# First products of a perceptron placed beside an attention's last softmax, rows turned beside its last sums, and channel mixing begun in the recurrence's tail

### What is the reference?

```python
# block 0: recurrent time mixing, then channel mixing
x  = x + (groupnorm(scan(r, k, v, w)) * g) @ Wo.T
xn = layernorm(x); sx = shift(xn) - xn
rr = sigmoid((xn + sx * maa_r) @ Wr.T)                 # "receptance"
kk = square(relu((xn + sx * maa_k) @ Wk.T))            # "keys", squared
x  = x + rr * (kk @ Wv.T)                              # "values"
# block 1: two cross attentions to the context, then a perceptron of width 2048
x = x + attention1(layernorm(x), ctx)
x = x + attention2(layernorm(x), ctx)
x = x + gelu(layernorm(x) @ w_fc1 + b1) @ w_fc2 + b2
# block 2: the rows of x are latents that attend to context and latents; a second perceptron
# block 3: one more attention to the context
```

### Which lines change?

Three stretches are reordered; every product is still made once.

- Channel mixing: the mixed inputs of half 0 (receptance and keys) and the receptance products of batches 0 to 3 move into the recurrence's tail, with the splits of the weights fk and fv. New weight slots and tiles let these lie beside the recurrence's tiles. Behind the tail the order on TensorE is: keys of half 0, the norm's transposes of half 1 among the values of half 0, receptance of half 1, keys of half 1, values of half 1. The splits of the next attention's q and k weights go behind the rows of batches 1 and 3 on GpSimd.
- Second attention's end: the first four hidden products of the first perceptron (half 0, group 0) are issued among the last unit's transposes, attention and output product. TensorE no longer waits at the ends of stages 3 and 4.
- First perceptron's end: the transposes of the rows, which opened the latents' stage, are issued behind the last sums, one batch late, with their high and low parts.

```diff
 def pe_rwkv(k):                                     # the tail of half 1
     pe_out_chunks(k, 1, 2, range(C - 1))
+    pe_out_chunks(k, 1, 3, range(C - 1))
     pe_variance(k, 1, C - 1)
-    pe_out_chunks(k, 1, 3, range(C - 1))
+    pe.wait_ge(*k.outer_done[1, 63])
+    pe_receptance(k, 0)
     pe_spread_root(k, 1, C - 1)
+    pe_receptance(k, 1)
+    pe_receptance(k, 2)
     for i in range(HB):
         pe_out_chunks(k, 1, i, range(C - 1, C))
+    pe_receptance(k, 3)
...
 def dve_rwkv(k):
+    dve_xm(k, "r", 0, 0)
+    dve.wait_ge(*k.scan_done[1, 63])
+    dve_xm(k, "r", 0, 1)
     dve_att(k, 1, C - 1)
+    dve_xm_low(k, "r", 0, 0)
+    dve_xm(k, "r", 0, 2)
     dve_centre(k, 1, C - 1)
+    dve_xm_low(k, "r", 0, 1)
+    dve_xm(k, "r", 0, 3)
+    dve_xm_low(k, "r", 0, 2)
+    dve_xm_low(k, "r", 0, 3)
+    dve_xm(k, "k", 0, 0)
     dve_variance(k, 1, C - 1)
...
 def pe_ffn(k):
-    pe_receptance(k, 0)
-    pe_receptance(k, 1)
-    for i in range(HB):
-        pe_norm_turn(k, "ln2", 1, i)
-    pe_receptance(k, 2)
-    pe_receptance(k, 3)
     for o in range(C):
         pe_ffn_keys(k, 0, o)
-    for b in range(HB, B):
-        pe_receptance(k, b)
-    for b in range(HB):
+    pe_norm_turn(k, "ln2", 1, 0)
+    pe_norm_turn(k, "ln2", 1, 1)
+    pe_ffn_values(k, 0)
+    pe_norm_turn(k, "ln2", 1, 2)
+    pe_norm_turn(k, "ln2", 1, 3)
+    for b in range(1, HB):
         pe_ffn_values(k, b)
         if b >= 2:
             pe_first_turn(k, b - 2)
+    for b in range(HB, B):
+        pe_receptance(k, b)
+        if b < 6:
+            pe_first_turn(k, b - 2)
     for o in range(C):
         pe_ffn_keys(k, 1, o)
-        if o < 2:
-            pe_first_turn(k, 2 + o)
...
 def pool_ffn(k):
     pool_root(k, HB, ("ln2", 1))
-    pool_split_weight(k, W_FFN["fk"])
-    pool_shift(k, "ln2", 1, k.xn1, k.sx1)
-    pool_split_weight(k, W_FFN["fv"])
-    pool_split_weight(k, W_X[0]["q"])
-    pool_split_weight(k, W_X[0]["k"])
+    pool_shift(k, "ln2", 1, k.xn, k.sx)
     for b in range(B):
         pool_root(k, 1, ("a1", b))
         pool_row(k, "a1", b)
+        if b == 1:
+            pool_split_weight(k, W_X[0]["k"])
         if b == 3:
+            pool_split_weight(k, W_X[0]["q"])
             pool_split_weight(k, W_X[0]["o"])
...
 def pe_xattn(k):                                    # after the last unit's steps
     for h in range(HK):
         pe_prob_turn(k, n, h)
+    pe_need_weight(k, W_M1)
+    pe_hidden(k, "1", 0, 0, range(2))
     pe_next_turn(k, 2, B - 2)
+    pe_hidden(k, "1", 0, 0, (2,))
     pe_attend(k, n)
+    pe_hidden(k, "1", 0, 0, (3,))
     pe_output(k, n)
     pe_next_turn(k, 2, B - 1)
...
 def pe_mlp(k, tag):
-        if g or tag == "1":
+        if g:
             pe_hidden(k, tag, g, 0)
...
-            if b and last_group(tag, g):
-                pe_rows_turn(k, b - 1)
-    if tag == "2":
-        pe_rows_turn(k, B - 1)
+            if b and g == 3:
+                pe_rows_turn(k, tag, b - 1)
+    pe_rows_turn(k, tag, B - 1)
...
 def pe_latents(k):
-    for b in range(B):
-        pe_turn(k, ("lt", b), k.X[:, b, :])
```

More of the change, by code:

```diff
@@ L61 @@
 ORDER = (["v", "k", "r", "v1_0", "g", "o", "v", "r", "k"] + [f"v1_{g}" for g in range(1, MADE)] + ["g", "o", "fr", "fk"]
-         + ["fv", "q1_0", "k1_0", "o1_0"] + [f"{w}1_{g}" for g in range(1, G) for w in ("qko" if g < MADE else "qkvo")] + UNIQUE[UNIQUE.index("q2_0"):])
+         + ["fv", "k1_0", "q1_0", "o1_0"] + [f"{w}1_{g}" for g in range(1, G) for w in ("qko" if g < MADE else "qkvo")] + UNIQUE[UNIQUE.index("q2_0"):])
 NSLOT = 4
@@ L74 @@
 W_E = ORDER.index("e_q")
-SLOT = ([0, 1, 0, 2, 1, 0, 1, 1, 0] + [2] * (MADE - 1) + [0, 1, 0, 1]
-        + [2, 3, 0, 1] + [(n + 2) % NSLOT for n in range(len(ORDER) - ORDER.index("q1_1"))])
+SLOT = ([0, 1, 0, 2, 1, 0, 1, 1, 0] + [2] * (MADE - 1) + [0, 1, 0, 2]
+        + [3, 1, 0, 2] + [(n + 3) % NSLOT for n in range(len(ORDER) - ORDER.index("q1_1"))])
 SLOT_BEFORE = [max([m for m in range(n) if SLOT[m] == SLOT[n]], default=None) for n in range(len(ORDER))]
@@ L540, in tail @@
     k.banks.rotate([("out", half, i) for i in range(HB)], [3, 4, 0, 1] if half else [3, 4, 7])
+    if half:
+        for c in range(C):
+            k.banks.use(("xm", "r", 0, c), (6, 2)[c % 2], True)
+        for b in range(HB):
+            k.banks.use(("rr", b), (5, 2)[b % 2])
+        for c in range(C):
+            k.banks.use(("xm", "k", 0, c), 6, True)
 def x_in_slot(k, slot, c):
@@ L966, in act_rwkv @@
                 act_decay_to_bank(k, half, o + 1)
+    for c in range(3):
+        act_xm(k, "r", 0, c)
     act_square(k, 1, C - 1)
+    act_xm(k, "r", 0, 3)
+    act_split_weight(k, W_FFN["fk"])
     act_root(k, 1, C - 1)
+    act_xm(k, "k", 0, 0)
+    act_xm(k, "k", 0, 1)
     act_gated(k, 1, C - 1)
+    act_xm(k, "k", 0, 2)
+    act.wait_ge(*k.outer_done[1, 63])
+    act_receptance(k, 0)
+    act_xm(k, "k", 0, 3)
+    act_receptance(k, 1)
+    act_split_weight(k, W_FFN["fv"])
+    act_receptance(k, 2)
 def z_of(k, ln, half, i):
-    return k.row if (ln, half) == ("ln1", 0) and i % 2 else k.Z
+    return {("ln1", 0): k.row, ("ln2", 1): k.Z2}.get((ln, half), k.Z) if i % 2 else k.Z
 def dve_z(k, ln, half, i, z_free):
@@ L993, in z_before @@
         return Z_ORDER[n - 2] if n >= 2 else None
+    if n >= 3 * HB:
+        return {0: Z_ORDER[n - 1], 1: None}.get(i, Z_ORDER[n - 2])
     return Z_ORDER[n - 1] if n > HB else Z_ORDER[HB - 2]
@@ L1185, in dve_rwkv @@
                 dve_rank_in(k, 1, n - RANK_AT)
+    dve_xm(k, "r", 0, 0)
+    dve.wait_ge(*k.scan_done[1, 63])
+    dve_xm(k, "r", 0, 1)
     dve_att(k, 1, C - 1)
+    dve_xm_low(k, "r", 0, 0)
+    dve_xm(k, "r", 0, 2)
     dve_centre(k, 1, C - 1)
+    dve_xm_low(k, "r", 0, 1)
[3 more added lines that the diff above has]
+    dve_xm(k, "k", 0, 0)
     dve_variance(k, 1, C - 1)
+    dve_xm_low(k, "k", 0, 0)
+    dve_xm(k, "k", 0, 1)
     dve_scale(k, 1, C - 1)
     dve_gated(k, 1, C - 1)
-    dve_rwkv_out(k, 1)
+    dve_xm_low(k, "k", 0, 1)
+    dve_xm(k, "k", 0, 2)
+    dve_xm_low(k, "k", 0, 2)
+    dve_xm(k, "k", 0, 3)
+    dve_xm_low(k, "k", 0, 3)
 def pool_shift(k, ln, half, xn, sx):
@@ L1264, in pool_rwkv @@
                 pool_split_weight(k, W_TIME[1]["v"] if half == 0 else W_FFN["fr"])
+    pool_split_weight(k, W_FFN["fk"])
     pool_gated(k, 1, C - 1)
+    pool_split_weight(k, W_FFN["fv"])
 def sp_value_rows(k, half):
@@ L1346, in sp_rwkv @@
     sp_load_weight(k, W_FFN["fk"])
+    sp_load_weight(k, W_FFN["fv"])
 def plan_ffn(k):
     u = k.banks
[L1352 to L1356, removed]
+    u.rotate([("xm", x, 1, c) for x in "rk" for c in range(C)], [0, 1, 2], two=("xm",))
+    lnturn = [("lnturn", "ln2", 1, i) for i in range(HB)]
+    keys = [("fk", 0, o) for o in range(C)] + lnturn[0:2] + [("fv", 0)] + lnturn[2:] + [("fv", 1), ("fv", 2), ("turn", 0, 0), ("fv", 3), ("turn", 0, 1)]
+    keys += [("rr", 4), ("turn", 0, 2), ("rr", 5), ("turn", 0, 3), ("rr", 6), ("rr", 7)] + [("fk", 1, o) for o in range(C)]
     keys += [("fv", 4), ("fv", 5), ("fv", 6), ("turn", 0, 4), ("fv", 7), ("turn", 0, 5), ("turn", 0, 6), ("turn", 0, 7)]
-    u.rotate(keys, [3, 4, 5, 6, 7], two=("turn", "fk"))
+    u.rotate(keys, [7, 6, 5, 3, 4], two=("turn", "fk"))
     k.w_last[W_FFN["fr"]] = ("rr", B - 1)
@@ L1366, in plan_ffn, with batch_of, receptance @@
         s.expect(norms)
-XM = [(x, half, c) for x, half in (("r", 0), ("k", 0), ("r", 1), ("k", 1)) for c in range(C)]
 def xm_to(k, x, half, c):
-    cols = half_columns(half)
-    return (k.Hh[:, c, cols], k.Hl[:, c, cols]) if x == "k" else (k.kh[:, c, cols], k.kl[:, c, cols])
+    if half:
+        return (k.Hh[:, c, HALF:NT], k.Hl[:, c, HALF:NT]) if x == "k" else (k.kh[:, c, :], k.kl[:, c, :])
+    return (k.xkh[:, c, :], k.xkl[:, c, :]) if x == "k" else (k.Hh[:, c, 0:HALF], k.Hl[:, c, 0:HALF])
+def batch_of(k, x, b, c):
+    high, low = xm_to(k, x, b // HB, c)
+    return high[:, columns(b % HB)], low[:, columns(b % HB)]
+def receptance(k, b):
+    return k.rr0[:, b, :] if b < 3 else k.rr[:, b - 3, :]
 def z_tile(k, b):
@@ L1387, in pe_receptance @@
             pe.wait_ge(*k.banks.drained(("xm", "r", b // HB, c)))
-        m = mm3(k.nc, k.banks.tile(key)[0:T, :], (k.kh[:, c, columns(b)], k.kl[:, c, columns(b)]),
-                weight(k, W_FFN["fr"], c, 0, D), c == 0, c == C - 1)
+        m = mm3(k.nc, k.banks.tile(key)[0:T, :], batch_of(k, "r", b, c), weight(k, W_FFN["fr"], c, 0, D), c == 0, c == C - 1)
     m.then_inc(*k.banks.filling(key))
@@ L1399, in pe_ffn_keys @@
             pe.wait_ge(*k.banks.drained(("xm", "k", half, c)))
-        m = mm3(k.nc, k.banks.tile(key)[:, 0:HALF], weight(k, W_FFN["fk"], c, o * P, P),
-                (k.Hh[:, c, cols], k.Hl[:, c, cols]), c == 0, c == C - 1)
+        m = mm3(k.nc, k.banks.tile(key)[:, 0:HALF], weight(k, W_FFN["fk"], c, o * P, P), xm_to(k, "k", half, c),
+                c == 0, c == C - 1)
     m.then_inc(*k.banks.filling(key))
@@ L1410, in pe_ffn_values @@
```

(137 more changed lines are left out.)

12 lines of the change are left out of this document (4 added, 8 removed).

### What did one profiled run look like?

The page is one execution under the profiler, slowest core; times in us unless marked ns, Lnnn a source line. Parts: engine busy times, 40 slices in busy tenths (PEclk is TensorE's granted clock), DMA queues, the critical chain, the costliest instruction groups (busy, mean ns, idle before and its releaser), DMA issues.

```text
span 3250.9 us, 43824 instructions
## 1 busy us (share of the span) xinstructions
PE 3082.3 (95%) x16648; PEld 2570.6 (79%) x16648; DVE 1358.9 (42%) x3056; ACT 1114.3 (34%) x2492; POOL 1008.2 (31%) x938
## 2 busy tenths in 40 slices
PE   6899888899999999999999999999899999998999
PEld 3555556898988888888888989888778877777887
DVE  5784876433333333333333323333411255553134
ACT  2333335333223222332232222233233355554332
POOL 4564553223113122232121221132244233345420
PEclk8898898999999999999999999999999999988999
DMA  6554641343122122122121121121011210111132
GB/s 212 184 181 157 193 147 55 117 139 108 55 73 100 71 77 84 63 78 74 71 90 71 71 85 57 72 102 59 35 59 45 80 39 29 43 36 55 52 113 89
DMA packets 96119, 285.93 MB, mean 88 GB/s; under 512 B 8280, under 2 KB 54872, under 8 KB 87080
## 3 DMA queue, kind: packets, MB, share of 16 engines
q1 hardware_dynamic: 95432, 282.44, 25.3%
q10 hardware_dynamic: 480, 0.69, 0.1%
HBM read 260.94 MB, written 22.15 MB: 87 GB/s over the span
## 4 chain that ended last, share of the span: by engine, by line
PE 77%; POOL 6%; DVE 6%; ACT 5%; issue 4%; DMA 2%; POOLq 0%; SPq 0%; ACTq 0%; DVEq 0%
PE bank L179 22%; PE bank L180 21%; PE bank L181 21%; PE bank L1790 5%; POOL W_lo L219 3%; PE bank L1775 2%; PE bank L2384 2%; DMA W_raw<-in_weights 2%; ACT W_hi L210 1%; PE bank L634 1%; DVE max L1983 1%; ACT prob L1872 1%; POOL y L1214 1%; PE bank L2398 1%; POOL x L1214 1%
## 5 line engine op out<-in xcount | busy, mean ns | idle before, releaser
L2064 POOL TENSOR_SCALAR prob<-prob,inverse 112x376 f32<-112x376 f32 x256 | 144.2, 583 | 1286.3 <-DVE inverse L1989 1286.3
L219 POOL TENSOR_TENSOR W_lo<-W_raw,W_hi 128x1024 fp32r<-128x1024 f32 x138 | 330.1, 2415 | 161.7 <-ACT W_hi L210 158.1
L179 PE MATMUL bank<-ctx_hi,W_hi 128*128 128x376 f32 x1024 | 353.5, 345 | 4.3 <-DVE K_lo L261 2.8
L261 DVE SCALAR_TENSOR_TENSOR K_lo<-bank,vectors,K_hi 128x375 fp32r<-128x375 f32 (+1 forms) x288 | 172.9, 606 | 411.1 <-ACT K_hi L252 411.1
L180 PE MATMUL bank<-ctx_lo,W_hi 128*128 128x376 f32 x1024 | 343.4, 335 | 0.0
L181 PE MATMUL bank<-ctx_hi,W_lo 128*128 128x376 f32 x1024 | 342.8, 335 | 0.0
L179 PE MATMUL bank<-act_hi,W_hi 128*128 128x448 f32 x800 | 319.4, 399 | 9.8 <-DVEq L338 5.6
L180 PE MATMUL bank<-act_lo,W_hi 128*128 128x448 f32 x800 | 299.0, 374 | 0.0
L1936 DVE TENSOR_TENSOR V<-bank,bv 128x512 f32<-128x512 f32 x168 | 116.2, 692 | 437.1 <-PE bank L1790 236.1
L181 PE MATMUL bank<-act_hi,W_lo 128*128 128x448 f32 x800 | 298.6, 373 | 0.0
L1872 ACT ACTIVATE prob<-bank,minus 112x376 f32<-112x376 f32 x256 | 143.7, 574 | 433.4 <-DVE minus L1986 433.4
(11 more groups left out here) (259 smaller groups left out, 6380.6 us busy)
## 6 DMA issues: line engine op xcount, KB each, us to landing
W_raw<-in_weights SPq DMA_DIRECT2D x69, 1024.0 KB, 4.9
ctx_hi<-ctx_split SPq DMA_DIRECT2D x64, 752.0 KB, 4.3
ctx_lo<-ctx_split SPq DMA_DIRECT2D x64, 752.0 KB, 5.8
v_spread<-v_rows SPq DMA_DIRECT2D x128, 224.0 KB
att<-in_ctxT SPq DMA_DIRECT2D x16, 376.0 KB, 5.3
ctx_split<-W_hi SPq DMA_DIRECT2D x16, 376.0 KB, 3.9
ctx_split<-W_lo SPq DMA_DIRECT2D x16, 376.0 KB, 4.9
W_hi<-ctx_split SPq DMA_DIRECT2D x32, 188.0 KB, 4.1
```

Source lines behind the costliest of these rows:

```text
L179: nc.tensor.matmul(dst, left[0], right[0], start=first, stop=False)
L219: pool.tensor_tensor(k.Wl[:, slot, cs, :], k.Wraw[:, cs, :], k.Wh[:, slot, cs, :].bitcast(F32), ALU.subtract).then_inc(*k.w_low.now((n, i)))
L261: dve.scalar_tensor_tensor(out=low, in0=src, scalar=bias, in1=high.bitcast(F32), op0=ALU.add, op1=ALU.subtract).then_inc(*k.banks.draining ...
L2064: pool.tensor_scalar(k.Pm[:, h, :], k.Pm[:, h, :], k.rsum[:, h:h + 1], 1.0, ALU.mult, ALU.mult).then_inc(*k.prob_done.now((n, h)))
```

### How fast was the old version?

| | before |
|---|---|
| median of 3 runs | 3248.79 us (3243.31 to 3250.49) |
| profiled execution, its own time | 3252.24 us |
| span of the profile | 3250.9 us |
| TensorE busy in matmuls | 3082.3 us, 95% of the span |
| VectorE, ScalarE, GpSimd busy | 1358.9, 1114.3, 1008.2 us |
| granted TensorE clock, mean | 0.968 |

### What happened to the run time?

The edit hardly moved the run time (-0.48%).

| | before | after |
|---|---|---|
| median (4 runs each) | 3246.83 us (3243.31 to 3250.49) | 3232.64 us (3228.75 to 3234.82) |
| ratio, with its 95% interval | | 0.9952 (0.994 to 0.9964) |
| span of the profile | 3250.9 us | 3227.4 us |
| TensorE busy in matmuls | 3082.3 us | 3071.8 us |
| granted TensorE clock, mean | 0.968 | 0.973 |

The kernel became 14.2 us faster, about 0.5%.

What follows compares the result with a forecast made beforehand. TensorE's products set the time in the steady stages; gains come at three seams where TensorE waits. They sum to 28 us, cut to 26 for slow clock in new bubbles: 3223 us, range 3211 to 3238 us.

Steps and rivals of the forecast that it cites:

- the perceptron's two ends: Hidden products moved to the second attention's end, about 7 us, and transposes mostly hidden at the perceptron's end, about 1 us.
- the second attention's end: At this seam four hidden products, about 10 us, move into idle time around the attention step; gain about 7 us.
- The output was to come 3 us later: At the second attention's end, the output comes some 3 us later as hidden products move in.
- the perceptron's last sums: At the perceptron's end 16 transposes and their splits mostly hide, but transposes still cost TensorE: gain about 1 us.
- channel mixing's 20 us: Largest seam: receptance fills the recurrence's tail, half 1's norm hides under half 0's keys and values; gain about 20 us.
- The tail was to grow by 6 us: Recurrence's tail grows by about 6 us, since variance, root and last output product queue behind receptance.
- bubbles of 8 us: Channel mixing behind the tail: products with bubbles of about 8 us, last key product near 548 us, 569.70 us before.
- The o split was said to stay ahead of the last norms: At channel mixing's end, the o weight's split, 5.22 us on GpSimd, stays ahead of the last norms.
- the strongest way to a slower kernel: Longer tail and GpSimd's q and o splits keep channel mixing's end in place: 3256 us; slower by over 0.2%: 0.04.

Runs made afterwards that it cites:

- all four splits cut: Against the change, GpSimd makes only one column in 512 of the low parts of weights fv, k, q and o; 3224.57 us, ratio 0.9929.

### Why was the prediction right in direction and too large?

The main cause of the measured 14.2 us: products that had stood behind TensorE's idle stretches were put into them, in channel mixing and at the perceptron's ends, with about equal weight. With the reordered channel mixing alone the kernel took 3240.1 us, and with the perceptron's reordered ends alone 3238.5 us, against 3247.9 us before: 7.8 and 9.4 us. Some 26 us were forecast (3223 us; measured 3232.64 us), because the share of channel mixing was put at 20 us. That the total is no further off is partly luck: the perceptron's two ends were put at 8 us together and gave some 11.6 by the profiles.

**Right: the second attention's end.** The forecast was that four hidden products move into idle time and bring 7 us. They brought more: from the last value rows to the perceptron's first product behind the stage's end it took 29.34 us before and 29.69 us after, with 48 more matmuls issued in it. Less the 0.35 us by which the stretch grew, these products gained about 9.8 us. The output was to come 3 us later and came 0.6 us later (its add began 22.99 us behind the value rows in place of 22.38): the attention step began 2 us later behind the inserted products, but ran 2.66 us in place of 5.13, with the stretch at a granted clock of 0.92 in place of 0.69. The perceptron behind it became 7.5 us shorter, about 10 us of products less (48 matmuls at some 0.21 us) and 2.7 us of transposes more (seven at 0.39 us).

**Right: the perceptron's last sums.** The seam behind them fell from 6.12 to 1.61 us; less the 2.7 us that the transposes cost among the sums, that is 1.8 us, where 1 us was forecast. The forecast counted 16 transposes; there were 32 behind the last sum's add, the first 16 of them while ScalarE still split a weight.

**Mis-sized: channel mixing's 20 us.** It gave 7.9 us between the recurrence's last read and the first queries (120.4 to 112.5 us). Two terms of that sum were too small, by some 5 and 7.6 us; that is about the 12 us that are missing.

- The tail was to grow by 6 us. The last output sum began 20.1 us after the last read before; after, the keys of half 0 began 31.2 us behind it, about 11 us more. The third receptance product needs the bank of the first, and TensorE waited 2.55 us for its sigmoid. That first product was done by 488 us, but ScalarE came to it only at 491.62 us and then loaded a table for 1.28 us. Behind this idle stretch the next seven matmuls were spaced by 0.43 us in place of 0.23, the lower of the clock's two levels (1.2 in place of 2.4 GHz), and the granted clock of those ten microseconds is 0.83. Wait and slow clock are about 4 of the 5 us. The split of the fv weight is not the cause: with it nearly free the keys came 30.4 us after the last read in one run and 32.9 us in another, and these two differ in the main by matmuls at the lower clock.

```profile
490.70 0.40 PE L181 MATMUL bank<-W_hi,act_lo 128*112 128x512 f32 x1
493.65 0.74 PE L179 MATMUL bank<-W_hi,act_hi 128*112 128x512 f32 x1 [2.55 <-ACT rr L1516]
...
491.62 1.28 ACT L1516 ACT_TABLE_LOAD   x1
492.91 0.60 ACT L1516 ACTIVATE rr<-bank 112x512 f32<-112x512 f32 x1
```

- Between the keys of half 0 and the last key of half 1, bubbles of 8 us were allowed and the last key was put near 548 us; it came near 562 us. Three transposes on TensorE wait 2.7 to 2.9 us each for a norm. One of these norms was held by GpSimd's 4.69 us split of the next k weight, in two ways at once: its root stood behind the split in GpSimd's order, and a VectorE add ahead of it took 4.39 us where 0.69 is usual. With the splits of fv and k cut to one column the whole stretch shrank by 5.0 us, to 107.5 us, about 4.2 of it behind the first keys and so from the k split. When that split was moved behind the roots of the later norms instead, these came in time, but another VectorE instruction stood still for 5.75 us: from the first keys to the values of half 1 it took 2.8 us longer than in the change, and nothing was gained in all (113.0 us). When the fv split was moved between the norms, it stopped a pair of norms, and the whole stretch became 4.5 us longer.

The Trainium skill, "SBUF — State Buffer", section "Summary: rules for kernel authors", says that when a VectorE instruction has two inputs in SBUF while a GpSimd instruction reads SBUF, the second one to issue is blocked until the first finishes. The traces agree: the stopped add reads two SBUF tiles and issued 0.86 us behind the split's start, and the product just before it, which reads a bank and one SBUF tile, took 0.68 us beside the same split. The other stopped instruction, with two SBUF inputs too, issued while GpSimd added a row and had to let the split behind that pass as well. How long the stop lasts differs, though. The split is two instructions, and the add got past only behind the second; with the splits of fv and k cut, an add beside the o split got in between the two and took 2.79 us:

```profile
559.36 2.79 DVE L1607 TENSOR_TENSOR residual<-f_tmp,residual 112x512 f32<-112x512 f32 x1
...
559.19 2.40 POOL L221 TENSOR_TENSOR W_lo<-W_raw,W_hi 128x1024 fp32r<-128x1024 f32 x1 [5.95 <-ACT W_hi L211]
561.55 2.84 POOL L221 TENSOR_TENSOR W_lo<-W_raw,W_hi 128x1024 fp32r<-128x1024 f32 x1
```

**Right in kind: the splits of q and o.** The o split was said to stay ahead of the last norms, and the strongest way to a slower kernel was that these splits, with the longer tail, hold channel mixing's end where it was. The o split did stay ahead: it ended at 572.55 us, where the root of the first of these norms began, and VectorE waited 2.85 us for that root. It cost some 2.4 us: from half 1's values to the first queries it took 18.6 us both with all four splits cut and with the o split moved out of channel mixing, where the change took 20.9 us and two other runs 21.0. In the sum over the stretch this can't be seen (107.7 us with four cut, 107.5 with two), because the tail of the run with four cut was 2.5 us longer, with more matmuls at the lower clock.

**Open.** The landmarks' differences add up to 19.6 us, and the medians to 14.2. The recurrence's last read came at 469.5 and 471.2 us in the two profiles with the old channel mixing and at 470.5 to 476.7 us in the six with the new one, some 3 us later in the mean. A slower recurrence would make up about half of the 5.4 us, but so few profiles with so much spread show only 0.8 us of it: in all six GpSimd's last two instructions there took 1.5 and 1.43 us in place of 1.13 and 1.05. The gain of the runs with cut splits is read from the stretch, one profile each; their medians (3225.85 and 3224.57 us) are not clear of the change's by their intervals. Nor was the order of shift and norms tried, to which 9.2 us of TensorE's waits may still belong.

### What carries over to other kernels?

Independent products put into the last unit of a pipeline that drains can be free twice over: they fill the gap, and TensorE's clock can stay up for the dependent steps between them (here 48 matmuls cost 0.35 us, at a granted clock of 0.92 in place of 0.69). Before a long elementwise instruction is moved on GpSimd, look at two things: what stands behind it in GpSimd's own order, and what VectorE will run beside it. Here moving it mended the first and ran into the second; making it shorter helped on both counts, though the cut splits leave out work that the kernel needs. Placing it where VectorE waits anyway was not tried. When an overlap is sized, count for each in-order engine what its first new instruction waits for; here the tail grew by 11 us and not by 6, and about 4 of these 5 us are one wait for a shared bank and the slow clock behind it. And a stretch that two changes leave at the same length is worth taking apart: here a gain of 2.4 us at its end was hidden by a loss of 2.5 us at its start.

### What did the runs show of the hardware that was not expected?

- A VectorE norm with one SBUF tensor input was stopped too: the pair at 514.10 us took 4.92 us (one of the two 4.46) beside a GpSimd split of 4.73 us, and 0.99 us in the change. So two SBUF tensor inputs are not the only case. The Trainium skill, "SBUF — State Buffer", section "Who interferes with whom", names `tensor_scalar`, as this norm is, among the operations that can, under conditions, enter a mode with both ports and then contend with GpSimd; the trace does not show the mode.
- The first sigmoid behind the recurrence's root costs ScalarE a table load of 1.28 us ahead of 0.60 us of work. Before, the same load stood at 501.25 us and TensorE did not wait for it; after, it is part of the 2.55 us that TensorE waits.
